# Attention product with the values: one piece of 512 queries at the end of a step instead of two pieces of 256

**Trace summary.** The page is one execution under the profiler, slowest core; times in us unless marked ns, Lnnn a source line. Parts: engine busy times, 40 slices in busy tenths (PEclk is TensorE's granted clock), DMA queues, the critical chain, the costliest instruction groups (busy, mean ns, idle before and its releaser), DMA issues.

```text
span 1650.2 us, 36682 instructions
## 1 busy us (share of the span) xinstructions
PE 1601.6 (97%) x13686; PEld 693.0 (42%) x13686; DVE 1358.1 (82%) x1400; ACT 1250.3 (76%) x2327; POOL 420.7 (25%) x484
## 2 busy tenths in 40 slices
PE   5989999999999999999999999999999999999998
PEld 2534433344434444344434444344434444344327
DVE  7778888887899779997899879997899879987905
ACT  5646777877787777877787877877787877887893
POOL 8435133025002330025001430025001430024101
PEclk9989999999999999999999999999999999999999
DMA  6721121200101010100101010100101010100000
GB/s 172 136 51 40 65 59 53 46 2 11 24 2 33 2 27 9 34 2 2 33 2 34 2 27 8 34 2 2 34 2 34 2 21 15 34 2 1 2 15 26
DMA packets 34127, 45.34 MB, mean 27 GB/s; under 512 B 5109, under 2 KB 20869, under 8 KB 33941
## 3 DMA queue, kind: packets, MB, share of 16 engines
q1 hardware_dynamic: 33952, 43.00, 11.7%
HBM read 27.68 MB, written 14.68 MB: 26 GB/s over the span
## 4 chain that ended last, share of the span: by engine, by line
PE 91%; ACT 3%; DVE 3%; issue 2%; DMA 1%; POOL 1%; SPq 0%; ACTq 0%; DVEq 0%
PE bank L490 33%; PE bank L470 27%; PE wide L451 11%; PE bank L583 6%; PE bank L591 3%; PE bank L429 2%; ACT ring L1072 2%; PE bank L555 2%; DVE maxes L779 2%; PE bank L500 1%; PE bank L541 1%; PE bank L417 1%; PE wide L591 1%; PE bank L398 1%; PE bank L461 0%
## 5 line engine op out<-in xcount | busy, mean ns | idle before, releaser
L779 DVE TENSOR_REDUCE maxes<-wide 128x2 f32<-128x1024 f32 x1024 | 1234.4, 1223 | 146.7 <-PE wide L451 146.0
L1072 ACT ACTIVATE ring<-bank 128x512 f32<-128x512 f32 x2010 | 1088.5, 596 | 251.7 <-PE bank L470 153.5
L470 PE MATMUL bank<-queries,keys 50*128 50x512 f32 x2010 | 739.9, 447 | 11.6 <-ACT ring L1072 8.3
L451 PE MATMUL wide<-keys,queries 48*128 48x512 f32 x2048 | 735.1, 448 | 5.5 <-DVE maxes L779 5.5
L490 PE MATMUL bank<-ring,values 128*17 128x256 f32 x7936 | 636.1, 392 | 4.3 <-ACT ring L1072 4.3
L470 PEld LDWEIGHTS bank<-queries,keys 50*128 50x128 f32 x2010 | 305.4, 185 | 450.1 <-ACT ring L1072 322.4
L451 PEld LDWEIGHTS wide<-keys,queries 48*128 48x128 f32 x2048 | 297.9, 185 | 18.8 <-issue 18.7
L490 PEld LDWEIGHTS bank<-ring,values 128*17 128x17 f32 x7936 | 131.5, 95 | 344.8 <-issue 207.4
L1275 POOL TENSOR_SCALAR mparts<-maxs 128x16 fp32r<-128x16 f32 x32 | 6.9, 215 | 423.1 <-DVE maxs L787 423.1
L1353 POOL TENSOR_TENSOR relu<-relu 128x512 f32<-128x512 f32 x56 | 58.3, 1042 | 190.2 <-ACT relu L1133 190.2
L1357 POOL TENSOR_TENSOR hidden<-relu,hidden 128x512 fp32r<-128x512 f32 x56 | 71.9, 1284 | 4.7
(11 more groups left out here) (147 smaller groups left out, 867.4 us busy)
## 6 DMA issues: line engine op xcount, KB each, us to landing
queries<-q_parts SPq DMA_DIRECT2D x96, 128.0 KB, 4.1
q_parts<-xT_lo SPq DMA_DIRECT2D x30, 256.0 KB, 2.0
x<-x SPq DMA_DIRECT2D x7, 512.0 KB, 5.9
out<-x SPq DMA_DIRECT2D x14, 256.0 KB, 2.2
keys<-k_parts SPq DMA_DIRECT2D x24, 128.0 KB, 4.8
ring<-x SPq DMA_DIRECT2D x2, 1024.0 KB, 6.8
x_slice<-x SPq DMA_DIRECT2D x2, 1024.0 KB, 11.6
queries<-mrows SPq DMA_DIRECT2D x128, 4.0 KB
```

The costliest lines, as they stand in the source:

```text
L451: ins = e.matmul(bank[:, half * BANK:(half + 1) * BANK], queries[rows, b % SLOTS, gp, q * P:(q + 1) * P], keys[rows, b % NG * GP + gp, at ...
L470: e.matmul(bank, keys[rows, b % NG * GP + g // 2, kt * P:(kt + 1) * P], queries[rows, b % SLOTS, g // 2, :]).then_inc(s_score, 1)
L779: e.tensor_reduce(maxes[:, b % 2, q, 2 * gp:2 * gp + 2, at], wide[n % 2][:, :].rearrange("p (j n) -> p j n", j=2), AX_X, ALU.max) \
L1072: e.activation(probs[n % RING], banks[USE["s", n][0]], ACT.Exp).then_inc(s_exp, 1)
```

**Timings so far.**

- Time, median of 3 (lowest to highest): 1649.31 us (1644.99 to 1650.58)
- Profiled execution, its time and its span: 1651.95 us, 1650.2 us
- Granted TensorE clock, mean: 0.995
- TensorE busy: 1601.6 us (97%)
- VectorE busy: 1358.1 us (82%), of it the maxima's reductions 1234.4 us (1024 of 1223 ns)
- ScalarE busy: 1250.3 us (76%), of it the exponentials 1088.5 us
- Chain that ended last, by engine: PE 91%, ACT 3%, DVE 3%, issue 2%
- The same chain, by line: product with the values (L490) 33%, scores (L470) 27%, products for the maxima (L451) 11%

**Task.**

```python
q = q.reshape(B, N, H, D).transpose(0, 2, 1, 3)        # N = 4096, H = 16, D = 16
k = k.reshape(B, Nk, H, D).transpose(0, 2, 1, 3)       # Nk = 2048
v = v.reshape(B, Nk, H, D).transpose(0, 2, 1, 3)
att = jnp.einsum('bhnd,bhmd->bhnm', q, k) * scale
att = jax.nn.softmax(att, axis=-1)
out = jnp.einsum('bhnm,bhmd->bhnd', att, v)
```

**Change tried.** The product with the values has one piece of 512 queries. For the steps 0 to 14 of a block it stands where the second piece stood, at the end of the next step; a block's last stays where it was. Four scores thus follow each other without a product with the values between them. PIECES and PIECE keep their values and only choose the place.

```diff
--- before.py
+++ after.py
@@ -473,25 +473,20 @@
             def times_v(step, piece):
 
 
-
                 b, kt = divmod(step, KT)
-                whole = kt == KT - 1
-                if whole and piece > 0:
+                if piece != (0 if kt == KT - 1 else PIECES - 1):
                     return
-                if piece == 0:
-                    e.wait_ge(s_exp, G * (step + 1))
-                    if step == 0:
-                        e.wait_ge(s_values, KT // 2)
-                        e.wait_ge(s_pv_zero, 1)
-                    elif kt == 0:
-                        e.wait_ge(s_sums, b)
-                cols = slice(0, CH) if whole else slice(piece * PIECE, (piece + 1) * PIECE)
+                e.wait_ge(s_exp, G * (step + 1))
+                if step == 0:
+                    e.wait_ge(s_values, KT // 2)
+                    e.wait_ge(s_pv_zero, 1)
+                elif kt == 0:
+                    e.wait_ge(s_sums, b)
                 for g in range(G):
-                    ins = e.matmul(pv_bank[32 * g:32 * g + VW, cols], values[:, kt, b % NG * G + g, :],
-                                   probs[(G * step + g) % RING][:, cols], start=(kt == 0 and piece == 0),
-                                   stop=whole, skip_group_check=True)
-                if whole or piece == PIECES - 1:
-                    ins.then_inc(s_pv, 1)
+                    ins = e.matmul(pv_bank[32 * g:32 * g + VW, :], values[:, kt, b % NG * G + g, :],
+                                   probs[(G * step + g) % RING], start=(kt == 0), stop=(kt == KT - 1),
+                                   skip_group_check=True)
+                ins.then_inc(s_pv, 1)
 
             def divide_sums(b):
                 i, bank = lend(("div", b))
```

**Effect.** New time over old: 1.0475, so slower.

The kernel after takes 1725.82 us (1723.50 to 1731.78, median of 4) against 1648.74 us before: 77 us more, a ratio of 1.0475 with a 95% interval of 1.0457 to 1.0493. The profiled execution took 1726.34 us, its span is 1724.5 us, and the granted clock is 0.995 as before.

The account below looks back on a forecast made before the run. TensorE was taken to set the 2.44 us plain step, with VectorE at the same length. A held fourth score makes it 2.54 us: 480 x (2.54 - 2.44) = 46 us more on 1649.3 us, so 1693 us, range 1655 to 1735 us.

Parts of the forecast that it names:

- The hold of the fourth score: Plain loop step: with three banks, the fourth score waits for the first's exponential, starting no earlier than 1.19 us, not 1.00.
- What stands behind the held score: Rest of the plain step: 0.33 us own pair, 0.98 us product, perhaps 0.04 to 0.1 us weight load; 2.54 us likely.
- The saving: Product with the values: whole 0.98 us against 1.10 us for two pieces, 0.12 us less in 480 steps, 58 us.
- VectorE and ScalarE can't give it back: Every step: the stall is on TensorE's path, and the other two engines can't recover it.
- The other side (1625 us): Fourth score not held, lengthened steps keep 0.12 us, VectorE's 2.45 us holds plain ones: about 1625 us; chance of faster 0.14.

**Why the prediction was right in direction and short in size.**

The prediction said 46 us slower, 1693 us, with a range of 1655 to 1735 us; measured were 77 us and 1725.8 us. Its own terms give a little more than it wrote: 480 x (2.54 - 2.44) is 48 us, and on 1649.3 us that is 1697 us.

**The main cause.** With the product only at a step's end, TensorE makes four score tiles in a row, but they share three PSUM banks. The fourth can't start before ScalarE has read the first: it starts 1.18 us into the step, and a plain step takes 2.60 us instead of 2.44 us. That this wait is the cause is shown from two sides. With the two old pieces of 256 queries put one behind the other at the new place the kernel took 1728 us, so it is the place and not the size of the piece. With every exponential halved, so that the bank comes free 0.2 us sooner, the change cost 13.7 us (1649.1 against 1635.4 us) instead of 77. The cure itself, a fourth bank for the scores in the loop, was not tried. In its last block the kernel has seven banks for the scores, and no products for the maxima; there the same change made it 4.6 us faster.

**The hold of the fourth score (right).** Put at 1.19 us from two durations of the trace before: 0.53 us from a score to its exponential, and 0.66 us from the exponential's start to the score that it frees. Measured 1.18 us. The turnaround of a bank, read from one place of the old trace, held in the new order of the work.

**What stands behind the held score (the step that was mis-sized).** The prediction had 0.33 us for the held score's own pair (the score and its neighbour, a product for the maxima) and 0.04 to 0.1 us for a weight load that isn't hidden, and took the lower end of that, for a step of 2.54 us. No run shows 0.04 to 0.1 us for such a load by itself. Measured are 0.44 us from the held score to the product, 0.11 us more than behind a flowing pair, and 2.60 us for the step. The missing 0.06 us in 465 to 480 steps are 28 to 29 us, nearly all of the 31 us by which the forecast was short. The prediction also counted 480 held steps; there are 465, as the 15 of the last block aren't held and gain. In the kernel with exponentials and reductions both halved, the weights of a flowing score are loaded 0.22 us ahead of it (876.83 for 877.05), those of the held one with it (both 877.69). The Trainium skill, TensorE: Matmul & The Clock Gate, section "Step-by-step: what each phase is for", says that TensorE pulls weight loads ahead of matmuls in flight; the trace agrees for the flowing score, and shows that a load which itself waits for the bank isn't pulled ahead. In the kernel after, a step's first score, right behind the product with the values, has its weights loaded with it too (both 849.41), and the next score follows it 0.11 us later than one in flow follows its own: 0.34 us against 0.23 us.

**The saving (right for the product, missed for the scores).** The prediction had one whole piece save 0.12 us a step over two pieces apart. With the two pieces side by side the product takes 0.99 us and whole 0.98 us, so these 0.12 us are the product's part of one change between scores and product. But the prediction also had TensorE ready for the fourth score at 1.00 us, 0.33 us for each pair. The third score in a row starts 0.23 us after the second, with no change of tiles between them; the fourth would start at about 0.80 us (an estimate: 0.57 + 0.23) if no engine held it. The step would then be about 0.80 + 0.33 + 0.98 = 2.11 us (an estimate as well, which no run reached), 0.33 us less than before: 0.12 us in the product and 0.21 us among the scores. The hold thus takes 0.38 us from TensorE and not 0.19, and this changes nothing in the sum, because the hold ends at a time that ScalarE sets.

**VectorE and ScalarE can't give it back (right).** VectorE has two reductions in 2.60 us and idles 0.23 to 0.25 us in each plain step, waiting for TensorE. It does delay one product for the maxima (the third starts 0.71 us into the step, and 0.58 us with halved reductions), but the fourth score comes later than that in any case: with the reductions halved it stayed at 1.18 us.

**The other side (1625 us) didn't happen.** The prediction's way to a faster kernel was that the first exponential is out before TensorE comes to the fourth score. With exponentials and reductions halved the fourth score was still held, to 0.97 us, but less, and the change did make the kernel faster, by 25.9 us (1594.9 against 1620.8 us), 14.8 us of them in the first 31 blocks. With the exponentials alone halved it didn't, since VectorE's 2.45 us a step then holds TensorE: steps of 2.39 and 2.55 us in turn, for 1649.1 us. The bank's hold (2.60 us a step) and VectorE (2.45 us) lie within 0.2 us of each other, and taking away the first only uncovers the second.

**What to carry to other kernels.**

Before bringing pieces of one kind of work together, count the buffers that the work between them needs: with n banks, the (n+1)th tile in a row waits for the first one's consumer, however idle this is on average (ScalarE was 76% busy before and 70% after). Its time is start-to-consumer plus consumer plus release, here 0.53 + 0.60 + 0.05 us, and can be read from the old trace, best where a block's edge already has such a row of tiles. Then price what follows the wait as a start from a stand, not as work in flow: here 0.44 us instead of 0.33.

**What the runs showed of the hardware.**

The price of a score with its neighbour for the maxima depends on what stood before it: 0.34 us behind the product with the values and 0.23 us behind another score. Up to the product it is 0.33 us in flow and 0.44 us from a stand. Of a change between the two shapes and back, 0.12 us lie in the product, whatever the size of its pieces, and by the estimate above some 0.21 us among the scores.

In the last block after the change, with banks enough, ScalarE sets the step: each exponential lasts up to 908 ns in the records, but three of them take 1.87 us and the next group of three starts 1.48 us later, so one starts every 0.49 us. The lines are the timeline of ScalarE from 1674 to 1677 us; the last group is cut off at its end.

```profile
1673.22 1.87 ACT L1067 ACTIVATE ring<-wide 128x512 f32<-128x512 f32 x3
1674.70 1.86 ACT L1067 ACTIVATE ring<-bank 128x512 f32<-128x512 f32 x3
1676.17 1.37 ACT L1067 ACTIVATE ring<-wide 128x512 f32<-128x512 f32 x2
```

Four of them are the 1.96 us of a step there. The recorded length of one instruction, 0.6 us in a plain step, counts for the bank that it reads; it isn't the engine's rate.
